# Second attention: projections of later batches inside the attention loop, head-inner parts in DRAM loaded by half batches

### Which function is being tuned?

```python
# second attention
def proj(W):
    y = jnp.einsum('oc,bct->bto', W, x)
    return y.reshape(B, T, 16, 16).transpose(0, 2, 1, 3)
Q, K, V = (proj(Wq), proj(Wk), proj(Wv))
att = jnp.einsum('bhqd,bhkd->bhqk', Q, K) * (1.0 / math.sqrt(16))
att = att + b[0]
m = mask[:, None, None, :]
att = att * m + (1.0 - m) * NEG_INF
att = jax.nn.softmax(att, axis=-1)
y = jnp.einsum('bhqk,bhkd->bhqd', att, V)
y = y.transpose(0, 2, 1, 3).reshape(B, T, C).transpose(0, 2, 1)
```

### What does the change do?

Only batches 0 and 1 are projected before the loop. While batch b is attended, unit g of it projects Q or K tile g of batch b+2, and units 1 and 2 project the two V tiles of batch b+1, all into one PSUM bank of their own, so the exponentials' scores have two banks in place of three. The first remainder of a split moves from VectorE to GpSimd. V is written straight to its padded buffer, without DRAM. The columns of Wq and Wk are permuted on the host, so that the heads of a half batch lie side by side in DRAM (8 KB rows), and the loads come in halves of ten transfers with a semaphore each: half 0 at the first unit of the batch ahead, half 1 at its third. GpSimd and VectorE share the four fills with ones, two of them beside the projections.

```diff
-    NPROJ = 4
+    NTILE = 4
+    AHEAD = 2 * NTILE
+    NPREP = B * NTILE
     RING = [0, 1, 2] * 5 + [1]
     BACK = [4, 2, 4] + [3] * 12 + [2]
-    q_parts = nc.dram_tensor("q2_parts", [B, 3, C2, T2], BF16, kind="Internal").ap()
-    k_parts = nc.dram_tensor("k2_parts", [B, 3, C2, T2], BF16, kind="Internal").ap()
+    q_parts = nc.dram_tensor("q2_parts", [B, CC, 3 * P, T2], BF16, kind="Internal").ap()
+    k_parts = nc.dram_tensor("k2_parts", [B, CC, 3 * P, T2], BF16, kind="Internal").ap()
     key_bias = nc.dram_tensor("key_bias", [B, 3, T2], BF16, kind="Internal").ap()
-    v_pad = nc.dram_tensor("v2_pad", [B, P, QT, H2 * PAD], F32, kind="Internal").ap()
...
-        xb = [sb(f"xb{i}", [P, CC, T2]) for i in range(2)]
         mask = sb("mask", [P, T2])
-        mask8, bias8 = sb("mask8", [B, T2]), sb("bias8", [B, 1])
-        off8, kb8, rest8 = sb("off8", [B, T2]), sb("kb8", [B, T2]), sb("rest8", [B, T2])
+        probs = [sb(f"probs2{i}", [P, T2]) for i in range(8)]
+        mask8, off8, kb8, rest8 = (probs[i][0:B, :] for i in range(4))
         kb_parts = sb("kb_parts", [B, 3, T2], BF16)
-        probs = [sb(f"probs2{i}", [P, T2]) for i in range(8)]
-        f, rest = probs[0:NPROJ], probs[NPROJ:2 * NPROJ]
-        parts = [sb(f"parts2{i}", [P, 3, T2], BF16) for i in range(NPROJ)]
-        v_sb = sb("v2_sb", [P, QT, H2, PAD])
+        bias8 = sb("bias8", [B, 1])
+        xb = sb("xb", [P, CC, T2])
+        f = [sb(f"f2{i}", [P, T2]) for i in range(2)]
+        rest = [sb(f"rest2{i}", [P, T2]) for i in range(2)]
+        parts = [sb(f"parts2{i}", [P, 3, T2], BF16) for i in range(2)]
         ident = sb("ident_c", [P, P])
         identb = sb("identb_c", [P, P], BF16)
         q_st = [sb(f"q2_st{i}", [ROWS, H2, T2], BF16) for i in range(2)]
         k_st = [sb(f"k2_st{i}", [ROWS, H2, T2], BF16) for i in range(2)]
-        v_st = [sb("v2_st", [P, QT, H2, PAD]), v_sb]
+        v_st = [sb(f"v2_st{i}", [P, QT, H2, PAD]) for i in range(2)]
...
-        ps_proj, ps_v = ps_s + ps_t[0:1], ps_t[1:3]
+        first_banks, first_v_banks = ps_s + [ps_p], ps_t
...
+            def load_mask(b):
+                wait(sp, s_f, NTILE * b)
+                sp.dma_start(mask[:], cond[bass.ds(b, 1), :].rearrange("o t -> (o t)").partition_broadcast(P)).then_inc(s_mask, 16)
+            def store(n, b, j):
+                sp.wait_ge(s_p2, n + 1)
+                to = (q_parts, k_parts)[j % 2][bass.ds(b, 1), j // 2]
+                sp.dma_start(to.rearrange("o (i r) t -> r (o i) t", r=P), parts[j % 2][:]).then_inc(s_pst[j % 2], 16)
+            def load(b, q, h, stored):
+                for i in range(2):
+                    sp.wait_ge(s_pst[i], stored)
+                heads = slice(HALF * h, HALF * (h + 1))
+                rows = lambda of, first, n: of[bass.ds(b, 1), h, first * P:(first + n) * P, :]\
+                    .rearrange("o (d h) t -> (o d) (h t)", h=HALF)
+                for at, part in enumerate((0, 0, 0, 1, 1, 2)):
+                    to = q_st[q][at * HD:(at + 1) * HD, heads, :]
+                    sp.dma_start(to.rearrange("d h t -> d (h t)"), rows(q_parts, part, 1)).then_inc(s_load[h], 16)
+                at = 0
+                for n in (3, 2, 1):
+                    to = k_st[q][at * HD:(at + n) * HD, heads, :]
+                    sp.dma_start(to.rearrange("d h t -> d (h t)"), rows(k_parts, 0, n)).then_inc(s_load[h], 16)
+                    at += n
                 kb = key_bias[bass.ds(b, 1)].rearrange("o i t -> (o i) t")
...
...
+                    if i == 1:
+                        wait(sp, s_pv, used)
...
+            load_mask(0)
+            for j in range(NTILE):
+                store(j, 0, j)
+            load_mask(1)
+            sp.wait_ge(s_kb, 7)
+            sp.dma_start(key_bias, kb_parts[:]).then_inc(s_kbst, 16)
+            sp.wait_ge(s_kbst, 16)
+            sp.wait_ge(s_id, 13)
+            sp.wait_ge(s_ones, 2)
+            for j in range(NTILE):
+                store(NTILE + j, 1, j)
+                if j % 2:
+                    load(0, 0, j // 2, 16 * (j // 2 + 1))
+            def unit(u, l, b0):
+                g, b = l % UPB, b0 + l // UPB
+                if not (fixed(u) and u == UNITS - 1):
+                    store_max(u + 1, l + 1, 4 * (u - 2))
+                if g == 0 and prepares(u):
+                    load_mask(b + 2)
+                if g % 2 == 0 and not (fixed(u) and u >= UNITS - UPB):
+                    load(b + 1, (l // UPB + 1) % 2, g // 2, 8 * (u - g + UPB) + 16 * (g // 2 + 1))
+                if not (fixed(u) and (u == 0 or not prepares(u - 1))):
+                    n, before = u + AHEAD - 1, b + 1 if g == 0 else b + 2
+                    store(n, before, (g - 1) % NTILE)
+            run_units(sp, unit, lambda: store_max(0, 0))
...
+            for i in range(2):
+                pool.memset(v_st[i][:, :, :, HD:PAD], 0.0).then_inc(s_id, 1)
+            pool.wait_ge(s_id, 9)
+            for i in range(2):
+                pool.memset(v_st[i][:, :, :, HD:HD + 1], 1.0).then_inc(s_id, 1)
+            for n, st in enumerate((k_st[1], q_st[1])):
+                pool.wait_ge(s_id, 11 + n)
+                pool.memset(st[NPAIR:ROWS, :, :], 1.0).then_inc(s_id, 1)
+            def remainder(n, i):
+                pool.wait_ge(s_p0, n + 1)
+                wait(pool, s_p2, n - 1)
+                pool.tensor_tensor(rest[i][:], f[i][:], parts[i][:, 0, :], ALU.subtract).then_inc(s_rest, 1)
+            def last_part(n, i):
+                pool.wait_ge(s_p1, n + 1)
+                pool.tensor_tensor(parts[i][:, 2, :], rest[i][:], parts[i][:, 1, :], ALU.subtract).then_inc(s_p2, 1)
...
+            for n in range(2 * NTILE):
+                remainder(n, n % 2)
+                last_part(n, n % 2)
+            def unit(u, l, b0):
+                if l % UPB == 0 and prepares_v(u):
+                    b = b0 + l // UPB
+                    pool.wait_ge(s_vproj, 2 * b + 2)
+                    pool.tensor_copy(xb[:].rearrange("p k t -> p (k t)"), x1[:, bass.ds((b + 1) * (CC * T2), CC * T2)])\
+                        .then_inc(s_xb, 1)
+                if prepares(u):
+                    remainder(u + AHEAD, l % 2)
+                if ahead(u):
+                    split_max(u + 2, l)
+                if prepares(u):
+                    last_part(u + AHEAD, l % 2)
+            def first_max():
+                split_max(0, 0)
+                split_max(1, 1)
+            run_units(pool, unit, first_max)
...
+            def first_part(n, i):
+                act.wait_ge(s_f, n + 1)
+                wait(act, s_pst[i], 8 * (n - i))
+                nc.scalar.copy(parts[i][:, 0, :], f[i][:]).then_inc(s_p0, 1)
+            def second_part(n, i):
+                act.wait_ge(s_rest, n + 1)
+                nc.scalar.copy(parts[i][:, 1, :], rest[i][:]).then_inc(s_p1, 1)
+            def v_out(b, q, i, bank):
+                act.wait_ge(s_vproj, 2 * b + (i + 1))
+                nc.scalar.copy(v_st[q][:, 2 * i:2 * i + 2, :, 0:HD],
+                               bank[:].rearrange("p (i h d) -> p i h d", i=2, d=HD)).then_inc(s_vout, 1)
+            for n in range(2 * NTILE):
+                first_part(n, n % 2)
+                second_part(n, n % 2)
+                if n == NTILE:
+                    for i in range(2):
+                        v_out(0, 0, i, first_v_banks[i])
...
-                        nc.scalar.activation(probs[4 * (k % 2) + i][:], ps_t[RING[4 * k + i]][:], ACT.Exp).then_inc(s_exp, 1)
-                        if k == 0 and i == 1 and not (isinstance(u, int) and u == UNITS - 1):
...
+                    if k == 2 and prepares(u):
+                        first_part(u + AHEAD, l % 2)
+                    if k == 3 and prepares(u):
+                        second_part(u + AHEAD, l % 2)
+                    if k == 3 and g in (1, 2) and prepares_v(u):
+                        wait(act, s_pv, 4 * (u - g))
+                        v_out(b + 1, (l // UPB + 1) % 2, g - 1, ps_p)
...
-            for i in range(2):
-                nc.vector.memset(q_st[i][NPAIR:ROWS, :, :], 1.0).then_inc(s_id, 1)
-                nc.vector.memset(k_st[i][NPAIR:ROWS, :, :], 1.0).then_inc(s_id, 1)
...
+            def projected(n, b, j, bank):
+                dve.wait_ge(s_proj, n + 1)
+                wait(dve, s_rest, n - 1)
+                if j % 2 == 0:
+                    nc.vector.tensor_scalar(f[0][:], bank[:], SCALE, None, ALU.mult).then_inc(s_f, 1)
                 else:
                     dve.wait_ge(s_mask, 16 * b + 16)
...
+                    nc.vector.tensor_tensor(f[1][:], bank[:], mask[:], ALU.mult).then_inc(s_f, 1)
+            for n in range(2 * NTILE):
+                projected(n, n // NTILE, n % NTILE, first_banks[n % NTILE])
+                if n == 0:
+                    nc.vector.memset(k_st[0][NPAIR:ROWS, :, :], 1.0).then_inc(s_ones, 1)
+                if n == 2:
```

(178 more changed lines are left out.)

29 lines of the change are left out of this document (8 added, 21 removed).

### What did one profiled run look like?

How to read it: one execution, slowest core, us unless ns; L and a number is a source line. 1 busy time by engine, 2 the same in 40 slices (tenths; PEclk the granted TensorE clock), 3 DMA queues, 4 the chain that set the end, 5 groups by cost and what they waited for, 6 DMA issues and landing times. The chain is left out here.

```text
span 3256.7 us, 102195 instructions
## 1 busy us (share of the span) xinstructions
PE 2799.2 (86%) x39174; PEld 2131.6 (65%) x39174; DVE 1926.3 (59%) x7151; ACT 1349.7 (41%) x3564; POOL 727.6 (22%) x1669
## 2 busy tenths in 40 slices
PE   7999999999996769888447677777889899999997
PEld 3599999999994336665222222222679799999996
DVE  4377777777773145553626556666263377777774
ACT  3243443443442224444123455555422255555553
POOL 0022222222222430000111000000007144444442
PEclk9955555555556979999777888988689899999998
DMA  3000000000002546552284644462301289999986
GB/s 130 1 0 0 0 0 0 0 0 0 0 0 101 96 73 58 45 50 22 79 166 122 74 65 54 53 71 36 120 14 47 94 232 237 237 237 237 237 237 154
DMA packets 175498, 275.14 MB, mean 84 GB/s; under 512 B 19816, under 2 KB 101992, under 8 KB 173272
## 3 DMA queue, kind: packets, MB, share of 16 engines
q1 hardware_dynamic: 151224, 217.99, 30.5%
q0 software_dynamic: 23104, 49.36, 8.6%
q10 hardware_dynamic: 1056, 6.29, 0.5%
HBM read 207.56 MB, written 69.43 MB: 85 GB/s over the span
## 5 line engine op out<-in xcount | busy, mean ns | idle before, releaser
L1399 PE MATMUL e_gu<-x_hi,gu_hi 128*128 128x256 f32 x1512 | 430.1, 284 | 14.6 <-DVE d_lo L1630 7.2
L1399 PE MATMUL e_gu<-x_hi,gu_lo 128*128 128x256 f32 x1512 | 429.6, 284 | 0.0
L1399 PE MATMUL e_gu<-x_lo,gu_hi 128*128 128x256 f32 x1512 | 428.1, 283 | 0.0
L1244 DVE TENSOR_REDUCE neg_max<-c_s 128x1 f32<-128x512 f32 x512 | 319.7, 683 | 163.2 <-PE c_s L1310 162.9
L1178 ACT ACTIVATE probs<-c_t 128x512 f32<-128x512 f32 x512 | 273.4, 601 | 224.5 <-PE c_t L1319 224.5
L410 PE MATMUL ps_r<-h,w_lo 128*128 128x8 f16 x4096 | 332.4, 169 | 0.0
L414 PE MATMUL ps_n<-h,w_hi 128*128 128x16 f16 x4096 | 331.5, 174 | 0.0
L410 PE MATMUL ps_n<-h,w_lo 128*128 128x8 f16 x4096 | 326.7, 168 | 0.0
L1310 PE MATMUL c_s<-k_st,q_st 99*128 99x512 bf16 x512 | 210.3, 414 | 132.1 <-DMA k_st<-key_bias 91.0
L414 PE MATMUL ps_z<-h,w_hi 128*128 128x16 f16 x4096 | 317.9, 174 | 0.0
L414 PE MATMUL ps_r<-h,w_hi 128*128 128x16 f16 x4096 | 314.3, 174 | 0.0
(11 more groups left out here) (270 smaller groups left out, 7036.2 us busy)
## 6 DMA issues: line engine op xcount, KB each, us to landing
raw_gu<-w_gate_up SPq DMA_DIRECT2D x49, 1408.0 KB, 6.3
raw_d<-w_down SPq DMA_DIRECT2D x49, 512.0 KB, 7.2
q_st<-q_parts SPq DMA_DIRECT2D x96, 256.0 KB, 10.8
q_parts<-parts SPq DMA_DIRECT2D x32, 384.0 KB, 2.8
k_st<-k_parts SPq DMA_DIRECT2D x48, 256.0 KB
raw_d<-w_down SPq DMA_DIRECT2D x49, 192.0 KB, 7.2
v_pad<-v_sb SPq DMA_DIRECT2D x8, 1024.0 KB, 5.1
k_parts<-parts SPq DMA_DIRECT2D x20, 384.0 KB, 2.5
```

The costliest lines, as they stand in the source:

```text
L1244: nc.vector.tensor_reduce(neg_max[l % 2][:, i:i + 1], ps_s[RING[i]][:], AX_X, ALU.max, negate=True)\
L1399: mm = pe.matmul(into[0:rows, half * TILE:(half + 1) * TILE], a[:, k, off:off + rows], b[:, k, :], start=(k == 0 and n == 0), stop=(k == K ...
```

### How fast was the old version?

| what | value |
|---|---|
| median of three executions | 3247.59 us (3240.77 to 3255.87) |
| the profiled execution's span, first to last instruction | 3256.7 us |
| TensorE busy, whole span | 2799.2 us (86%) |
| VectorE busy, whole span | 1926.3 us (59%) |
| ScalarE busy, whole span | 1349.7 us (41%) |
| GpSimd busy, whole span | 727.6 us (22%) |
| stretch 1564 to 1748 us (projections): TensorE, VectorE, DMA share | 94.77 us, 79.49 us, 0.56 |
| stretch 1748 to 2295 us (loop): TensorE, VectorE, DMA share | 418.31 us, 344.55 us, 0.48 |

### What was predicted before the run?

The prediction took the chain of splits to bound the projections, and a nearly full TensorE plus load stalls to bound the loop. Sum: 3247.6 - 114 (front) - 33 (loop) = 3100 us, range 3065 to 3145.

### Faster or slower?

New time over old: 0.9528, so faster.

The changed kernel takes 3096.06 us (median of four, 3094.63 to 3102.01) against 3250.97 us for the kernel before on the same chip: ratio 0.9528, 95% interval 0.9509 to 0.9548. The profiled spans are 3095.1 and 3256.7 us.

A forecast was written before the change was run, and what follows sets the result against it.

The forecast's parts named there:

- The front loses 114 us: Projections ahead of the loop: six of eight batches leave, about 70 us stay in place of 184, so 114 us less.
- Stalls are 104 us, and nearly all go: Attention loop: 104 of 523 us are stalls; half loads in long rows, two units ahead, leave 5 us of them.
- The tiles cost 65 us on TensorE: Loop: projections return to TensorE as 24 Q or K and 14 V tiles at 1.7 us each, 65 us.
- The third bank costs 0.5 us a unit, and slack absorbs as much: Loop: losing the third bank costs perhaps 0.5 us a unit, 16 us, and slack absorbs about as much.
- The other side: Loop: two banks and extra copies stretch units to about 20 us, loop 640, time 3250 to 3265 us; chance of slower 0.02.

### Why was the prediction right, and where its steps missed?

The forecast was 3100 us (3065 to 3145), faster by 147.6; measured were 3096.1 us, faster by 154.9. Below, the front is the stretch from the last transposed score of the first attention to the first score of the second, and the loop runs from the first to the last transposed score of the second.

**Main cause.** The gain came from taking the load stalls out of the attention loop. In the kernel before TensorE waited 13 us for a batch's load at each of seven batch boundaries, and the unit there took 28.5 us in place of 13.1. With the new loads alone, all projections still ahead of the loop, the kernel took 3130.8 us against 3253.5: 122.6 of the 155 us. Its loop fell from 522.8 to 413.1 us, and its boundary units to 13.1. The rest of the change on top of that is worth some 30 us (ratios 0.9619 and 0.9528): against that kernel the front shrinks from 201.1 to 84.8 us and the loop grows from 413.1 to 498.0, which leaves 31 us. Three quarters of what is saved ahead of the loop is paid back inside it.

Not all of those 116 us come from moved projections. The first projection starts 33.8 us after the last transposed score of the first attention, in place of 56.9, mostly because fewer fills with ones stand ahead of it. Of these 23 us the two fills that now stand between the first tiles, 6.9 us each, give back at most 14. No run isolates the fills, so what moving the projections alone is worth stays open between 8 us and 31 (31 less 23, an estimate).

The shares also depend on the order. The changed kernel with 1 KB rows and whole batches put back took 3177.5 us. Counted from there, the moved projections and what goes with them are worth 76 us and the form of the loads 81, as longer units hide part of a load.

**"The front loses 114 us" (184 to about 70).** It lost 128 (212.6 to 84.8). Of the 14 us missed, 8.6 are a misread start. The prediction took the fill at 1564.1 us for the first, but the first of the four begins at 1555.5:

```profile
1555.51 6.88 DVE L1191 MEMSET q_st<- 6x8192 bf16 x1 [2.05 <-issue]
```

So the stretch from the first fill to the first score was 192.9 us and not 184. In the changed kernel it is 65.1 us and not 70, the other 5 us: TensorE starts after 14.1 us of fills where 25 were reckoned, the eight tiles with the two fills between them take 43.5, and 7.5 remain to the first score where 12 were reckoned.

The reason given was wrong in part too. The prediction held that the chain of splits through three engines paces the projections. In the trace before, VectorE waits for the mask rows 76.4 us in seven waits: 6 us in ordinary batches and 39.9 us once, as that row was issued behind the first load of the loop. With the mask rows alone issued by ScalarE the kernel before took 3216.6 us against 3248.1, a batch 10.3 us in place of 15. So 31 us of the stage's cost came from where the mask rows were issued and could be had without moving a projection. No run joined this with the new loads alone, where VectorE still waits 64.8 us for mask rows. If the two gains added up, all projections ahead of the loop would take about 3100 us (an estimate: 3130.8 less 31), as the changed kernel does.

The Trainium skill, "DMA: Bandwidth & Descriptors", section "Rules for kernel authors", says that spreading transfers over issuing engines brings no bandwidth, only issue time, as all use the same 16 engines. Moving the mask rows agrees in part: ScalarE issues a row sooner (256 KB, as it is broadcast to 128 partitions), but the row also lands sooner, in 3.7 us in place of 5.9 in the median, and a batch gains 5 us. None of the bulk was moved, so no run here shows what that would bring.

**"Stalls are 104 us, and nearly all go" (5 us left).** Right: the loop lost 109.7 us with the new loads alone, and no stall was left. The 133.6 us of idle time that the prediction read beside it count three of the seven stalls twice, under the matmul and under its weight load; TensorE's own idle time was 91.0 us, and what the stalls cost beyond it fits the lower clock behind each, 0.50 for 4 us in the one looked at. The prediction gave the credit to half loads in long rows issued two units ahead without saying which matters. In the changed kernel either one is enough for most of it: with 1 KB rows put back and halves kept the loop takes 498.5 us, with whole batches put back and long rows kept 503.7, against 498.0. With both put back it is 561.4, about 9 us a boundary, as full DMA engines move 120 to 125 GB/s with short rows and 155 to 179 with long ones, and a batch then misses its time. Part of those 9 us is that run's own, its second half starting late.

**"The tiles cost 65 us on TensorE" (24 of Q and K, 14 of V, 1.7 us each).** The sum was about right, its terms were not. From unit lengths in the changed kernel: 13.7 us with no tile, 14.8 with a V tile, 15.5 to 15.8 with a Q or K tile, 16.6 to 16.8 with both. So 24 Q and K tiles cost 1.8 to 2.1 us each, at most 50 us, and 14 V tiles 1.1 us each, 15 us. A Q or K tile holds TensorE 1.8 us, start to the next score's start:

```profile
1717.72 1.98 PE L1312 MATMUL c_p<-x,w2k 128*128 128x512 f32 x4
1719.55 0.38 PE L1342 MATMUL c_s<-k_st,q_st 99*128 99x512 bf16 x1
```

A V tile holds it 1.7 us (1726.23 to 1727.96). In the unit without one TensorE waited 0.69 us for a row maximum about there, and in the unit with one it did not; that would fill a wait and make it cheap. This reading of the V tile's price was argued from the timeline and not isolated by a run.

**"The third bank costs 0.5 us a unit, and slack absorbs as much."** The first half was close and the second failed. Two banks in place of three for the transposed scores in the kernel before lengthen an undisturbed unit from 13.0 to 13.7 us or more, as TensorE's waits for exponentials grow from 13.3 to 92.1 us in most of the loop, and the kernel takes 3264.3 us against 3248.1. In the changed kernel these waits are 104.2 us and nothing absorbs them: 413.1 (loop of the new loads alone) + at most 65 for tiles + 20 for 31 units at 0.65 us is at most 498.1, and 498.0 was measured where 490 were forecast. The 20 us of the bank were partly made up: no stall was left where 5 us were allowed, and the loop without stalls is 413.1 us where 32 equal units made 419. The errors of the front (14 us too little gained) and of the loop (8 us too much) partly cancelled.

**The other side.** As the strongest way to a slower kernel the prediction named units of 20 us, held back by two banks and the extra copies. They did not come: with both tiles and the extra copies a unit was 16.8 us.

### What carries over to other kernels?

Before work is moved into a loop to fill it, remove the loop's own waits and price the two apart: here the loads alone gave 122.6 of 155 us, and the loop took back 85 of the 116 us that the rest saved ahead of it. Read which transfer ends each wait in a stage that seems bound by its compute chain, and when it was issued; a mask row issued behind bulk transfers can pace it. Where a change takes a bank from a ring, measure it as a run of its own, as it costs in every turn. When a view sums idle time, see whether a matmul and its weight load are both in the sum.

### What was not expected of the hardware?

In the changed kernel two of the four fills with ones run on GpSimd while VectorE makes the key bias. Two VectorE operations on [8, 512] floats, 0.41 us each in the kernel before (first fence), took 6.06 and 7.11 us there, each ending within 0.3 us of the GpSimd fill that it started beside (second fence):

```profile
1588.05 0.41 DVE L1195 TENSOR_SCALAR off<-mask 8x512 f32<-8x512 f32 x1
1588.50 0.42 DVE L1197 TENSOR_SCALAR rest<-off 8x512 f32<-8x512 f32 x1
```

```profile
1546.92 6.92 POOL L1127 MEMSET k_st<- 6x8192 bf16 x1
1548.05 6.06 DVE L1239 TENSOR_SCALAR probs<-probs 8x512 f32<-8x512 f32 x1 [4.96 <-DMA bias<-c_b]
1553.89 7.09 POOL L1127 MEMSET q_st<- 6x8192 bf16 x1
1554.15 7.11 DVE L1241 TENSOR_SCALAR probs<-probs 8x512 f32<-8x512 f32 x1
```

The next VectorE operation started after the fills had ended and took 0.74 us, as in the kernel before. The Trainium skill, "SBUF — State Buffer", section "Who interferes with whom", says that a VectorE operation in a two-port mode and GpSimd lock each other out of a shared port pair for a whole instruction. The trace agrees as to the whole instruction, with 15 and 17 times the duration; it does not show the mode. It cost nothing here beyond the fills themselves, since TensorE waited for the same fills until 1561.0 us.
